# One third of a feature pass moves from VectorE to GpSimd in a staged attention loop

**Trace summary.** One profiled execution on the slowest core, in us unless ns is written; L12 is line 12 of the kernel. 1 busy time (PEld: TensorE's weight loads), 2 busy tenths in 40 slices (PEclk: granted clock), 3 DMA queues, 4 the chain that ended last, 5 costly groups with the idle time before them and its releaser, 6 DMA issues. The chain is left out here.

```text
span 7400.1 us, 98927 instructions
## 1 busy us (share of the span) xinstructions
PE 5546.7 (75%) x25873; PEld 2334.1 (32%) x25873; DVE 5855.0 (79%) x6424; ACT 4367.4 (59%) x5647; POOL 4672.6 (63%) x2209
## 2 busy tenths in 40 slices
PE   1101018888888888888888888888888888886887
PEld 1101003333333333333333333333333333332555
DVE  4234119999999999989999999999899999996444
ACT  3233117676777677667667676777677667764111
POOL 1122128787777778778777787787788777774000
PEclk6555559999999999999999999999999999997666
DMA  5776845555555555555555555555555555553010
GB/s 144 175 188 162 220 153 158 162 163 163 168 169 163 161 163 163 162 159 170 167 167 163 166 167 163 162 169 164 163 165 164 166 160 166 169 163 122 20 29 23
DMA packets 303806, 1140.45 MB, mean 154 GB/s; under 512 B 36941, under 2 KB 67892, under 8 KB 288756
## 3 DMA queue, kind: packets, MB, share of 16 engines
q1 hardware_dynamic: 303220, 1133.75, 52.0%
HBM read 797.41 MB, written 343.39 MB: 154 GB/s over the span
## 5 line engine op out<-in xcount | busy, mean ns | idle before, releaser
L756 PE MATMUL f_slots<-f_wq,f_wk 108*128 108x384 f16 x13828 | 3130.7, 336 | 517.1 <-DVE f_prod L982 271.8
L982 DVE SCALAR_TENSOR_TENSOR f_expo<-f_slots,f_expo 128x768 f32<-128x768 f32 x2592 | 2459.9, 949 | 386.4 <-PE f_slots L756 190.8
L982 DVE SCALAR_TENSOR_TENSOR f_prod<-f_slots,f_prod 128x768 f32<-128x768 f32 x2592 | 2454.6, 947 | 36.4 <-PE f_slots L756 33.0
L1022 POOL TENSOR_TENSOR f_prod<-f_prod,f_expo 128x768 f32<-128x768 f32 x864 | 1858.1, 2151 | 772.5 <-DVE f_prod L982 764.8
L756 PEld LDWEIGHTS f_slots<-f_wq,f_wk 108*128 108x128 f16 x13828 | 1055.5, 99 | 2763.1 <-DVE f_prod L982 1051.0
L1016 POOL TENSOR_TENSOR f_expo<-f_expo,f_last 128x768 f32<-128x768 f32 x865 | 1593.6, 1842 | 358.0 <-ACT f_last L875 351.6
L747 PE MATMUL f_slots<-f_ex 98*128 98x384 f16 x5190 | 1023.5, 334 | 141.5 <-DMA f_vv<-s_v 79.6
L875 ACT ACTIVATE f_last<-f_slots 128x768 f32<-128x768 f32 x865 | 701.9, 811 | 698.3 <-PE f_slots L756 696.0
L868 ACT ACTIVATE f_prod<-f_slots 128x768 f32<-128x768 f32 x865 | 699.5, 809 | 691.3 <-PE f_slots L756 691.3
L882 ACT ACTIVATE f_pow<-f_prod,f_r 128x768 f32<-128x768 f32 x864 | 802.9, 929 | 96.6 <-POOL f_prod L1022 96.6
L1005 POOL TENSOR_TENSOR f_uu<-f_uu,f_vb 128x1152 f32<-128x1152 f32 x297 | 783.8, 2639 | 72.7 <-DMA f_vb<-s_ktrig 52.3
(11 more groups left out here) (131 smaller groups left out, 3145.3 us busy)
## 6 DMA issues: line engine op xcount, KB each, us to landing
f_wq<-s_feat SPq DMA_DIRECT2D x195, 648.0 KB
f_wk<-s_feat SPq DMA_DIRECT2D x195, 648.0 KB
s_feat<-f_part SPq DMA_DIRECT2D x396, 288.0 KB, 5.3
f_uu<-s_qtrig SPq DMA_DIRECT2D x301, 216.0 KB
f_vb<-s_qtrig SPq DMA_DIRECT2D x301, 216.0 KB
f_uu<-s_ktrig SPq DMA_DIRECT2D x297, 216.0 KB
f_vb<-s_ktrig SPq DMA_DIRECT2D x297, 216.0 KB
f_odd<-s_qpows SPq DMA_DIRECT2D x66, 576.0 KB
```

Of the source, the lines that this page charges most:

```text
L756: mm = nc.tensor.matmul(slots[:, slot, k, 0:QC], wk[:, par, pair, kt], wq[:, par, pair, q], start=True, stop=True)
L982: nc.vector.scalar_tensor_tensor(limb, slots[:, CHAIN_SLOTS[c % 2], :, 0:QC], GNORM, limb, ALU.mult, ALU.mult).then_inc(chained, 1)
L1022: nc.gpsimd.tensor_tensor(prod[:, w % RING], prod[:, w % RING], expo[:, w % RING], ALU.mult).then_inc(completed, 1)
```

**Old kernel.**

| | before |
|---|---|
| median of 3 runs | 7408.15 us (7406.07 to 7412.08) |
| the profiled execution, and its span | 7401.95 us, 7400.1 us |
| DVE busy in the span | 5855.0 us, 79% |
| PE busy | 5546.7 us, 75% |
| POOL busy | 4672.6 us, 63% |
| ACT busy | 4367.4 us, 59% |
| DVE low half, L960 | 297 of 1700 ns |
| ACT high half, L854 | 297 of 1156 ns |
| POOL even powers, L1010 | 131 of 2640 ns |
| 3500 to 4000 us: DVE, PE, POOL, ACT busy | 463.86, 437.31, 394.19, 351.28 us |
| 3500 to 4000 us: granted TensorE clock, DMA share | 0.96, 0.55 |

**Task.**

```python
h = _L0_tok_ref(x, L0_tok_W)                    # (8, 1024, 128)
h = jnp.concatenate([h, txt], axis=1)           # (8, 1152, 128)
h = h + attention(_layernorm(h))                # below
h = h + ffn(_layernorm(h))
# attention, 8 heads of 16 dimensions, for each of 8 x 8 (batch, head) pairs:
diff = q[:, :, :, None, :] - k[:, :, None, :, :]
s = jnp.where(near0, R, jnp.sin(R * safe) / safe)   # safe = diff away from 0
score = jnp.prod(s, axis=-1)                        # over 16 dimensions
a4 = score ** 4
attn = a4 / (jnp.sum(a4, axis=-1, keepdims=True) + EPS)
out = jnp.einsum('bhqk,bhkd->bhqd', attn, v)
```

**Change tried.** The low half leaves DVE. ACT first scales the product in place by GSCALE (`scale_up`) and, one unit later, copies it to the high f16 half; POOL then subtracts the high half from the scaled product (`split_rest`), two units after its `split_high` and four after its `multiply`. POOL does `join` ahead of `multiply`. The DMA queue takes the next head's values and features ahead of other transfers of the same tile. The exponent jobs and even powers sit at other units. The two wait thresholds of `load_head` are written in another form with the same values.

```diff
@@ -530,9 +530,9 @@
 STORES_OF = [2 * len(stores_of(t)) for t in range(TILES)]
 slot_sum = lambda counts, slot, before: sum(counts[t] for t in range(slot, before, SLOTS))
 JOBS = {17: (2, 0, 0), 18: (2, 0, 1), 20: (2, 0, 2), 21: (2, 1, 0), 23: (2, 1, 1), 24: (2, 1, 2),
-        26: (3, 0, 0), 0: (1, 0, 1), 2: (1, 0, 2), 3: (1, 1, 0), 5: (1, 1, 1), 6: (1, 1, 2)}
+        0: (1, 0, 0), 1: (1, 0, 1), 2: (1, 0, 2), 3: (1, 1, 0), 4: (1, 1, 1), 5: (1, 1, 2)}
 JPH = 2 * NQ
-EVENS = {2: (1, 1), 15: (2, 0), 19: (2, 1), 24: (3, 0)}
+EVENS = {2: (1, 1), 14: (2, 0), 20: (2, 1), 26: (3, 0)}
 ROUNDS = (2, 1)
 
 
@@ -579,7 +579,7 @@
         w_in = [sem("f_w_in0"), sem("f_w_in1")]
         v_in = [sem("f_v_in0"), sem("f_v_in1")]
         out_stored = [sem("f_out_stored0"), sem("f_out_stored1")]
-        multiplied, high, rest, evened = sem("f_multiplied"), sem("f_high"), sem("f_rest"), sem("f_evened")
+        multiplied, lifted, high, rest, evened = sem("f_multiplied"), sem("f_lifted"), sem("f_high"), sem("f_rest"), sem("f_evened")
         chain_filled, exponent_filled, first_filled, last_filled = (sem("f_chain_filled"), sem("f_exponent_filled"),
                                                                     sem("f_first_filled"), sem("f_last_filled"))
         job_made, high_made, job_done = sem("f_job_made"), sem("f_high_made"), sem("f_job_done")
@@ -637,7 +637,7 @@
                             else:
                                 sp.wait_ge(feat_stored[slot], 16 * (slot_sum(STORES_OF, slot, TILES) * m + slot_sum(STORES_OF, slot, CROSS + 1)))
                         if not (type(m) is int and m == 0):
-                            sp.wait_ge(chain_filled, MULS * (STEP * (m - 1) + (STEP if par else FREE)))
+                            sp.wait_ge(chain_filled, 3 * (MULS * STEP // 3 * m) if par else 2 * (MULS * STEP // 2 * m + MULS // 2 * (FREE - STEP)))
                         feat = S["feat"][bass.ds(2 * (m + par) - par, 1)].rearrange("o s a f p n -> (o s) a f (p n)")
                         for side in range(2):
                             for place, which in enumerate(((0, 1, 0), (0, 0, 1))[side]):
@@ -674,29 +674,28 @@
 
                     def body(j, first):
                         for tile in range(TILES):
+                            if tile == 6:
+                                load_head(2 * j + 2, j + 1, 0)
                             if tile == 0:
                                 store_feat(j, TILES - 1)
+                                load_v(2 * j + 1, j, 1)
+                                load_head(2 * j + 1, j, 1)
                             else:
                                 store_feat(j + 1, tile - 1)
+                            if tile == 6:
+                                load_v(2 * j + 2, j + 1, 0)
                             load_uv(*((j + 1, tile + 2) if tile + 2 < TILES else (j + 2, tile + 2 - TILES)))
-                            if tile == 0:
-                                load_head(2 * j + 1, j, 1)
-                            if tile == 1:
-                                if not first:
-                                    out_group(j - 1, 2)
-                                load_v(2 * j + 1, j, 1)
+                            if tile == 1 and not first:
+                                out_group(j - 1, 2)
                             if tile == 2:
                                 load_pows(2 * j + 2, 0)
                             if tile == 3:
                                 load_pows(2 * j + 2, 1)
                             if tile == 4:
                                 out_group(j, 0)
-                            if tile == 6:
-                                load_head(2 * j + 2, j + 1, 0)
                             if tile == 7:
+                                load_pows(2 * j + 3, 0)
                                 out_group(j, 1)
-                                load_v(2 * j + 2, j + 1, 0)
-                                load_pows(2 * j + 3, 0)
                             if tile == 8:
                                 load_pows(2 * j + 3, 1)
 
@@ -779,8 +778,6 @@
                         for i in range(NQ):
                             for k in range(2):
                                 exponent_part(0, side, i, k)
-                    for k in range(2):
-                        exponent_part(1, 0, 0, k)
 
                     def head_ready(h, m, par):
 
@@ -845,13 +842,19 @@
                         nc.scalar.activation(ex[:, par, side, 0, i * QC:(i + 1) * QC], feat_ps[0:LROWS, 0:QC], ACT.Identity,
                                              bias=lift[:, side:side + 1]).then_inc(high_made, 1)
 
-                    def split_high(g, tile):
+                    def scale_up(g, tile):
 
                         slot = tile % SLOTS
                         act.wait_ge(multiplied, TILES * g + tile + 1)
+                        nc.scalar.activation(uu[:, slot, :], uu[:, slot, :], ACT.Copy, scale=GSCALE).then_inc(lifted, 1)
+
+                    def split_high(g, tile):
+
+                        slot = tile % SLOTS
                         if not (type(g) is int and g == 0 and tile < SLOTS):
                             act.wait_ge(feat_stored[slot], 16 * (slot_sum(STORES_OF, slot, TILES) * g + slot_sum(STORES_OF, slot, tile)))
-                        nc.scalar.activation(part[:, slot, 0, :], uu[:, slot, :], ACT.Copy, scale=GSCALE).then_inc(high, 1)
+                        act.wait_ge(lifted, TILES * g + tile + 1)
+                        nc.scalar.activation(part[:, slot, 0, :], uu[:, slot, :], ACT.Copy).then_inc(high, 1)
 
                     def exponent_ahead(u, w):
 
@@ -902,8 +905,8 @@
                         for i in range(NQ):
                             exponent_job(0, 0, side, i)
                     for tile in range(TILES):
+                        scale_up(0, tile)
                         split_high(0, tile)
-                    exponent_job(1, 1, 0, 0)
                     exponent_ahead(0, 0)
                     last_ahead(0)
                     first_ahead(0, 0)
@@ -915,11 +918,13 @@
                             if (w - 2) % KT == KT - 1 and not (first and w < 2):
                                 read_sums(*((j, w - 2) if w > 1 else (j - 1, STEP + w - 2)))
                             last_ahead(u + 1)
-                            if w % EVERY == 1:
-                                split_high(j + 1, w // EVERY)
                             first_ahead(u + 1, w + 1)
                             if not (first and w == 0):
                                 square(u - 1, w - 1)
+                            if w % EVERY == 1:
+                                scale_up(j + 1, w // EVERY)
+                            if w % EVERY == 2:
+                                split_high(j + 1, w // EVERY)
                             if w in JOBS:
                                 ahead, side, i = JOBS[w]
                                 exponent_job(2 * j + ahead, ahead % 2, side, i)
@@ -953,20 +958,9 @@
                                                        lift[:, side:side + 1], ex[:, par, side, 0, i * QC:(i + 1) * QC],
                                                        ALU.add, ALU.subtract).then_inc(job_done, 1)
 
-                    def split_rest(g, tile):
-
-                        slot = tile % SLOTS
-                        dve.wait_ge(high, TILES * g + tile + 1)
-                        nc.vector.scalar_tensor_tensor(part[:, slot, 1, :], uu[:, slot, :], GSCALE, part[:, slot, 0, :],
-                                                       ALU.mult, ALU.subtract).then_inc(rest, 1)
-
                     for side in range(2):
                         for i in range(NQ):
                             exponent_job(0, 0, side, i)
-                    for tile in range(TILES):
-                        split_rest(0, tile)
-                    exponent_job(1, 1, 0, 0)
-
                     def step(j):
                         for w in range(STEP):
                             u = STEP * j + w
@@ -984,8 +978,6 @@
                                 if c == 5 and w in JOBS:
                                     ahead, side, i = JOBS[w]
                                     exponent_job(2 * j + ahead, ahead % 2, side, i)
-                                if c == 5 and w % EVERY == 1:
-                                    split_rest(j + 1, w // EVERY)
 
                     step(0)
                     for j in range(1, AT_ONCE):
@@ -1004,6 +996,12 @@
                         pool.wait_ge(uv_in[slot], 16 * (slot_sum(LOADS_OF, slot, TILES) * g + slot_sum(LOADS_OF, slot, tile + 1)))
                         nc.gpsimd.tensor_tensor(uu[:, slot, :], uu[:, slot, :], vb[:, slot, :], ALU.mult).then_inc(multiplied, 1)
 
+                    def split_rest(g, tile):
+
+                        slot = tile % SLOTS
+                        pool.wait_ge(high, TILES * g + tile + 1)
```

(20 more changed lines are left out.)

**Predicted.** The attention loop was taken as bound, DVE's work first and PE, ACT and POOL in lockstep. POOL's 5.83 us plus 0.3 of waits gives 6.13 us a unit, 0.42 less than 6.55; times 864, 363 us: 7050 us, between 6950 and 7190.

**Outcome.** Change in run time: +6.3%.

The changed kernel takes 7869.89 us (median of 4, 7866.34 to 7905.06) and the kernel before, beside it, 7407.11 us (median of 4): ratio 1.0635, 95% interval 1.0604 to 1.0665. The loss is 463 us; the profiled execution spans 7864.5 us.

A forecast was written before the change was run, and what follows sets the result against it.

The forecast's parts named there:

- 0.57 us a unit off the engine that paces the loop: Attention loop, DVE: moving off the low half, 1.71 us mean in one unit of three, saves 0.57 us a unit.
- POOL's final product goes back from 2.16 to 1.84 us: POOL in the loop: overlap with DVE's low half stretches the final product; without it, 1.84 us like the join.
- The subtraction is priced like the multiply, 2.64 us: POOL's added subtraction over 1152 columns: 2.64 us like the multiply of that shape, or 0.88 us a unit.
- the slow subtraction: POOL: f16 operands make it some 5 us, 6.6 us a unit, about 7480 us; slower by over 0.2% had 0.04.
- ACT goes to 5.0 us a unit, which fits: ACT in the loop: 0.39 us a unit more, from 4.6 to 5.0, fitting with less slack between evictions.
- POOL becomes the pacer at 5.83 us, plus 0.3 us of waits: Attention loop: POOL's 5.83 us a unit paces or shares pacing; with about 0.3 us of waits kept, 6.13 us.
- The earlier value and feature loads may give some tens of us: Transfers: earlier loads may gain some tens of us, about offset by added serial work ahead of the loop.

**Why the prediction was wrong.**

It forecast 7050 us, 357 us less than before; the kernel took 7869.9 us, 463 us more. A step is two heads or 27 units, and a unit took 6.55 us before and 7.10 us after.

**Main cause.** The change makes each low half (the f16 remainder of a product, which is stored with the high half and whose making frees the product's buffer) three units later than before, so the last ones of a step are made after the step's end. Their stores, the next head's 3.9 MB of features and the next product rows then meet in one transfer queue, and their buffers come free too late: POOL waits 17.0 us a step for product rows, and DVE, ACT and PE wait behind it. Runs that change the place of the low half show it. On the kernel before, with the change's queue order, DVE still making the low halves and nothing changed but their place, three units later cost 605 us (7624.2 to 8228.8 us). In the changed kernel, with POOL's subtraction two units earlier (and the even powers one unit earlier to make room), 314 of the 463 us came back (7556.4 us); with the old queue order the same two units were worth 312 us (8015.0 to 7703.1 us). With the feature loads cut to 64 columns a row the changed kernel took 7224.9 us and the kernel before 7214.8: 451 of the 463 us exist only beside these loads.

**"0.57 us a unit off the engine that paces the loop": right in size, wrong in worth.** DVE lost the 1.71 us low half in each third unit and then stood idle for 646 us of 4000 ahead of its `expo` products, against 273 before.

**"POOL's final product goes back from 2.16 to 1.84 us": right.** It took 1.82 us. The Trainium skill, *SBUF — State Buffer*, section "SBUF: two separate sides", says that a DVE operation with two SBUF inputs and a GpSimd operation hold a shared port pair as an exclusive lock. The traces agree: before, a final product that began during DVE's low half took some 2.87 us and others 1.82, and a low half that began during a POOL product took 3.11 us, where the median was 1.35.

**"The subtraction is priced like the multiply, 2.64 us": good, 2.38 us.** So the slow subtraction that was named as the strongest way to a loss wasn't it.

**"ACT goes to 5.0 us a unit, which fits": the size was right (4.9 us), that it fits failed.** ACT's busy time leaves out that it alternates with PE on one PSUM buffer, and that PE waits for ACT's second squaring. With the feature loads cut to 64 columns the changed kernel's unit was 6.35 us and not the 6.13 forecast, and PE waited 299 us of 4000 for the squaring (13 us in the kernel before with the same cut). With ACT's scaling pass left out as well, the unit was 6.15 us, the time 153 us less and that wait 166 us. Before, the high half stood in a gap in which ACT would have waited for PE, after the `last` copy; the new places are outside these gaps. That the place matters beside the extra pass is read from the traces, no run shows it alone.

**"POOL becomes the pacer at 5.83 us, plus 0.3 us of waits": the work held, the waits failed.** POOL was busy for 5.6 us a unit. The 0.3 us were DVE's waits in the kernel before, added to POOL's work; in the changed kernel POOL itself stood idle for 1.5 us a unit, 0.63 us of it for product rows, which makes the 7.10. With the feature loads cut to 64 columns in both kernels the change saved nothing (7224.9 against 7214.8 us) where 363 us were forecast.

**"The earlier value and feature loads may give some tens of us": failed, and it depends.** On the kernel before the new order alone cost 215 us (7624.2 us): the queue stood for 671 us of 4000 at requests whose buffers PE still used (1.2 us before), with the product rows behind them. In the changed kernel the order is worth 145 us, as with the old order it took 8015.0 us and PE waited 310 us of 4000 for values. The Trainium skill, *DMA: Bandwidth & Descriptors*, section "Queues, rings and completion order", says that each DMA engine consumes the descriptors of a queue in ring order. The trace is in line with it: product rows asked for just after the features weren't there until 30 us later.

**The step that was missing** is the deadline of each buffer: when its last reader frees it, what stands in the queue ahead of its next load, and when that load is needed. The prediction added up the engines' work and had no such term; the transfers stood in it only as a gain. In one step read from the trace before, 39 us lay between the last request for the product rows and their use; in one of the changed kernel POOL was ready for them 15 us after the request and waited another 16.

**Open.** The 150 us that remain when POOL's subtraction comes two units earlier aren't split between POOL's wait for the high half (242 us of 4000), the queue's wait for PE's buffers (334 us), the one unit that the low half is still late and ACT's second pass. With the old queue order as well, 297 us remain (7703.1 us). What the move to POOL is worth depends on the rest: at 7869.9 us the changed kernel is 359 us faster than the kernel before with the new queue order and low halves just as late (8228.8 us), and no run tells the moved work from POOL's join ahead of its multiply there.

**What to carry to other kernels.**

When work in a pipelined loop moves to another engine, list the buffers that it frees and the transfers that wait for it, and keep its place in time; a delay of three units cost 605 us here, more than the 363 us that the move was to bring. Count an engine that alternates with another on one buffer by the length of the round trip, not by its busy time, and put extra work into the gaps where it waits anyway. The order of one queue is no gain in itself: the same new order cost 215 us in one kernel and was worth 145 us in the other. A request whose buffer isn't free yet holds up all requests behind it, so put it behind those that can go.

**What the runs showed of the hardware.**

- The cost of the lateness isn't one of bandwidth over the loop. In the changed kernel, between 3600 and 3616 us, while POOL waited, the DMA engines were busy for 0.44 and moved 144 GB/s; in the 15 us before it was 0.79 and 179 GB/s.
- An issue in the transfer queue, usually 0.65 to 0.8 us, took 3.9 us at 3596.15 and 6.35 us for two stores at 3589.70 in the changed kernel, some 10 us after the features were asked for; in the kernel before, one took 7.17 us after its features. The queue's own instructions slow down, and so later requests come later.
- The waits cost PE its clock as well. In the changed kernel it was granted 1.00 (2.4 GHz) while busy for 12.51 of 15 us, and 0.50 (1.2 GHz) in the 10 us after the wait in which it had been busy for 6.69 of 16 us.
